# First attention of a two-layer decoder: projections and rotations by pairs of heads, three score banks, norm copies and transposes at another place in the slot

### What does this kernel compute?

```python
def _L0_attn_ref(x, Wq, Wk, Wv, Wo, omega, mu_raw, sigma_raw, ...):
    ...
    def cproj(W):
        z = x @ W
        D = W.shape[1] // 2
        zc = jax.lax.complex(z[..., :D], z[..., D:])
        return zc.reshape(B_, N_, H_, DH_)
    q, k, v = (cproj(Wq), cproj(Wk), cproj(Wv))
    om = jnp.concatenate([omega, -omega], axis=-1)
    ang = t[:, None, None] * om[None]
    phase = jax.lax.complex(jnp.cos(ang), jnp.sin(ang))
    qr = q * phase[None]
    kr = k * phase[None]
    ...
    E = jnp.exp(jnp.clip(-mu[:, None, None] * dt[None], MIN_EXP, 0.0))
    s = jnp.einsum('bihd,bjhd->bhij', qr, jnp.conj(kr)).real
    qn = (q.real ** 2 + q.imag ** 2).sum(-1).transpose(0, 2, 1)
    kn = (k.real ** 2 + k.imag ** 2).sum(-1).transpose(0, 2, 1)
    ...
    maha = jnp.maximum(qn[..., None] + (E * E)[None] * kn[:, :, None, :] - 2.0 * E[None] * s, 0.0) / V[None]
    logits = coef * jnp.log1p(maha / nu[None, :, None, None]) - 0.5 * DH_ * jnp.log(V)[None]
    logits = jnp.where(causal[None, None], logits, -jnp.inf)
    A = jax.nn.softmax(logits, axis=-1)
    out = jnp.einsum('bhij,bjhd->bihd', A.astype(v.dtype), v)
    ...
```

### What does the change do?

Two heads share a projection: slot 2p projects the queries of heads 2p and 2p+1, slot 2p+1 their keys, with the real parts of both heads in one tile and the imaginary parts in another. VectorE multiplies each of the two tiles by cosine and by sine over all 128 partitions; GpSimd subtracts and adds. The tables of cosine and sine hold 8 pairs instead of 16 heads. The norms of a pair are summed, copied and transposed together. The scores of a pair are taken in one slot of two, with 64 rows of partitions for each head, into two of three score banks. The logits of a head come before the distance of the next one in VectorE's slot, the copies of the norms stand at the front of ScalarE's slot, and the pipeline is one slot longer.

```diff
+PR = H0 // 2
...
+        turned = [wk[4:8], [table_space[:, H0 * N + i * W:H0 * N + (i + 1) * W] for i in range(4)]]
...
-        DRAIN = H0 + 1
+        DRAIN = H0 + 2
...
+        def score_bank(h):
+            return bank[4 + h % 3]
+
         def prob_T_bank(h):
 
-            return 6 if h < H0 - 5 else (h - (H0 - 5)) % 2
+            return 2 if h < H0 - 5 else (h - (H0 - 5)) % 2
...
# VectorE
                 if s < H0:
-                    for i, sm, dn in ((0, q_proj, q_parts), (2, k_proj, k_parts)):
-                        if i and rotated:
-                            rotated()
-                        src = bank[i // 2]
-                        if s > 0:
-                            dve.wait_ge(qk_rot, tally(g, d, 2 * H0, 2 * s - 1 + i // 2))
-                        dve.wait_ge(sm, n(s + 1))
-                        v.tensor_tensor(rows(wk[i]), rows(src), bc_h(cosT, s), ALU.mult)
-                        for o, p in half:
-                            last = v.tensor_tensor(rows(wk[i + 1][o]), rows(src[p]),
-                                                   sinT[o, s].unsqueeze(1).broadcast_to([DH0, GB, N]), ALU.mult)
-                        last.then_inc(dn, 1)
-                h = s - 2
...
+                    if s > 0:
+                        dve.wait_ge(qk_rot, tally(g, d, 2 * H0, 2 * s))
+                    dve.wait_ge(re_proj, n(s + 1))
+                    v.tensor_tensor(rows(wk[0]), rows(bank[0]), bc_h(cosT, s // 2), ALU.mult)
+                    v.tensor_tensor(rows(wk[1]), rows(bank[0]), bc_h(sinT, s // 2), ALU.mult).then_inc(re_parts, 1)
+                    if rotated:
+                        rotated()
+                    dve.wait_ge(im_proj, n(s + 1))
+                    v.tensor_tensor(rows(wk[2]), rows(bank[1]), bc_h(sinT, s // 2), ALU.mult)
+                    v.tensor_tensor(rows(wk[3]), rows(bank[1]), bc_h(cosT, s // 2), ALU.mult).then_inc(im_parts, 1)
+                h = s - 4
...  (logits)
+                h = s - 3
...  (distance of the scores)
# ScalarE
+                i = s - 1
+                p = (s - 3) // 2
+                if s % 2 == 1 and 0 <= p < PR:
+                    act.wait_ge(norms, tally(g, d, PR, p + 1))
+                    fn(nrm[:, p % 2], ...
+                if 0 <= i < H0 and i % 2 == 1:
+                    square(i)
+                h = s - 5
...  (exponentials)
+                if 0 <= i < H0 and i % 2 == 1:
+                    act.wait_ge(norm_sums, n(i + 1))
+                    fn(norm_rows[:].rearrange("p t n -> p (t n)"), bank[3][:, 0:2 * N], ACT.Copy).then_inc(norm_sums_sb, 1)
+                if 0 <= i < H0 and i % 2 == 0:
+                    square(i)
...  (copies of values and of transposed probabilities, logarithm)
# GpSimd
+                    re, im = turned[s // 2 % 2][2 * (s % 2):2 * (s % 2) + 2]
+                    pool.wait_ge(im_parts, n(s + 1))
+                    if s >= 4:
+                        pool.wait_ge(score, n(2 * (s // 2 - 2) + 2))
+                    q.tensor_tensor(re[:], wk[0][:], wk[2][:], ALU.subtract).then_inc(qk_rot, 1)
+                    q.tensor_tensor(im[:], wk[1][:], wk[3][:], ALU.add).then_inc(qk_rot, 1)
# TensorE
+            def project(s, g, d):
...
+                w = res[("wq0", "wk0")[s % 2]]
+                if s > 0:
+                    pe.wait_ge(re_parts, n(s))
+                mm(bank[0][:], w[:, s // 2 * 2], x_T[:]).then_inc(re_proj, 1)
+                if s > 0:
+                    pe.wait_ge(im_parts, n(s))
+                mm(bank[1][:], w[:, s // 2 * 2 + 1], x_T[:]).then_inc(im_proj, 1)
...
-            def scores_of(h, g, d):
+            def scores_of(p, g, d):
...
+                qk = turned[p % 2]
+                S = [score_bank(2 * p), score_bank(2 * p + 1)]
+                pe.wait_ge(diag_done, n(2 * p + 1))
+                if p >= 1:
+                    pe.wait_ge(logits, n(2 * p - 1))
+                mm(S[0][:], dec[:, 2 * p], wk[22][:], stop=False)
                 for b in range(GB):
-                    last = mm(rows(S)[:, b], rows(wk[4 + h % 2])[:, b], rows(wk[6 + h % 2])[:, b],
-                              start=False)
-                last.then_inc(score, 1)
+                    for c in range(2):
+                        for u in range(2):
+                            ur = slice(DH0 * u, DH0 * u + DH0)
+                            last = mm(rows(S[u])[:, b], rows(qk[c][ur])[:, b], rows(qk[2 + c][ur])[:, b],
+                                      start=u == 1 and b == 0 and c == 0, stop=u == 0)
+                            if u == 0 and b == GB - 1 and c == 1:
+                                last.then_inc(score, 1)
+                pe.wait_ge(diag_done, n(2 * p + 2))
+                mm(S[1][:], dec[:, 2 * p + 1], wk[10][:], start=False).then_inc(score, 1)
...
                 pe.wait_ge(prob, n(h + 1))
-                if 0 < h < H0 - 5:
-                    pe.wait_ge(prob_T_sb, n(h))
+                if h < H0 - 5:
+                    pe.wait_ge(v_sb, n(h + 2))
...
-                for s in range(H0 + 7):
+                for s in range(H0 + 8):
...
                     if heads and s < H0:
-                        queries_of(s, g, d)
-                        keys_of(s, g, d)
+                        project(s, g, d)
...
+                    if heads and s % 2 == 0 and 0 <= s - 1 < H0:
+                        norm_sums_of(s - 1, g, d)
                     if heads and 0 <= s - 6 < H0:
-                        transpose_probs(s - 6, g, d)
-                    if heads and 0 <= s - 1 < H0:
+                        values_of(s - 6, g, d)
+                    if heads and 0 <= s - 8 < H0 - 1:
+                        add_head(s - 8, g, d)
+                    if heads and s % 2 == 1 and 0 <= (s - 3) // 2 < PR:
+                        scores_of((s - 3) // 2, g, d)
+                    if heads and 0 <= s - 7 < H0:
+                        transpose_probs(s - 7, g, d)
+                    if heads and s % 2 == 0 and 0 <= (s - 2) // 2 < PR and s >= 2:
+                        norms_of((s - 2) // 2, g, d)
+                    if heads and s % 2 == 1 and 0 <= s - 1 < H0:
                         norm_sums_of(s - 1, g, d)
...
```

More of the change, by code:

```diff
@@ L87, in decoder @@
         sgn, top_rows, low_rows, ones_col = (cols[:, i:i + 1] for i in range(4))
[L88 removed]
+        pair_cols = cols[:, 40:72]
         head_mask1 = cols[:, 8:16]
@@ L96, in decoder @@
         table_space = sb("table_space", 128, 6 * H0 * N)
-        cosT, sinT, dec, dec_inv, wgt, bias_t = (
-            table_space[:, i * H0 * N:(i + 1) * H0 * N].rearrange("p (h n) -> p h n", h=H0) for i in range(6))
+        cosT, sinT = (table_space[:, i * PR * N:(i + 1) * PR * N].rearrange("p (h n) -> p h n", h=PR) for i in range(2))
+        dec, dec_inv, wgt, bias_t = (
+            table_space[:, i * H0 * N:(i + 1) * H0 * N].rearrange("p (h n) -> p h n", h=H0) for i in range(2, 6))
+        turned = [wk[4:8], [table_space[:, H0 * N + i * W:H0 * N + (i + 1) * W] for i in range(4)]]
         x5T_all, x5_all = (table_space[:, i * G * W:(i + 1) * G * W].rearrange("p (g n) -> p g n", g=G)
@@ L115, in decoder @@
         q_scale = sb("q_scale", 128, 1)
-        ang, turns, red = (work[:, i * W:(i + 4) * W].rearrange("p (h n) -> p h n", h=H0) for i in (12, 16, 20))
+        ang, turns, red = (work[:, i * W:(i + 2) * W].rearrange("p (h n) -> p h n", h=PR) for i in (12, 16, 20))
         x_row, x_T, ctx_T = sb("x_row", 128, GB, D), sb("x_T", 128, W), sb("ctx_T", 128, W)
@@ L145, in decoder @@
         centre, centred = sb("centre", 128, GB), sem("centred")
-        half_var, root = sb("half_var", 128, GB), sb("root", 128, GB)
-        nrm = sb("nrm", 128, 2, 8)
+        half_var = sb("half_var", 128, GB)
+        nrm = sb("nrm", 128, 2, 2, 2, GB)
         norm_rows = sb("norm_rows", 128, 2, N)
@@ L390, in _ @@
             PI = 3.1415925
-            for h in range(H0):
+            for h in range(PR):
                 last = v.tensor_scalar(ang[:, h], tramp[:], res["freq"][:, h:h + 1], None, ALU.mult)
@@ L462, in inverse_root @@
             def inverse_root(n):
-                half, y, y2 = half_var[:], n.rstd[:], root[:]
+                half, y, y2 = half_var[:], n.rstd[:], n.ln[:]
                 link(v.tensor_scalar(half, n.mv[:, :, 1], 0.5, 0.5e-5, ALU.mult, ALU.add))
@@ L491, in _ @@
             bc_h = lambda t, h: t[:, h].unsqueeze(1).broadcast_to([128, GB, N])
-            half = ((slice(0, DH0), slice(DH0, 128)), (slice(DH0, 128), slice(0, DH0)))
             def attn0_slot(s, g, d, rotated=None):
                 n = lambda k: tally(g, d, H0, k)
-                h = s - 5
+                h = s - 6
                 if 0 <= h < H0:
@@ L530, in attn0_slot @@
                         dve.wait_ge(exped, n(h))
-                    link(v.scalar_tensor_tensor(rows(wk[12]), rows(bank[4 + h % 2]), coef[:, h:h + 1],
+                    link(v.scalar_tensor_tensor(rows(wk[12]), rows(score_bank(h)), coef[:, h:h + 1],
```

(119 more changed lines are left out.)

28 lines of the change are left out of this document (9 added, 19 removed).

### Where does the old version spend its time?

How to read it: one execution, slowest core, us unless ns; L and a number is a source line. 1 busy time by engine, 2 the same in 40 slices (tenths; PEclk the granted TensorE clock), 3 DMA queues, 4 the chain that set the end, 5 groups by cost and what they waited for, 6 DMA issues and landing times.

```text
span 2404.7 us, 39753 instructions
## 1 busy us (share of the span) xinstructions
PE 1926.3 (80%) x14136; PEld 1370.9 (57%) x14136; DVE 1677.4 (70%) x4073; ACT 1108.3 (46%) x3152; POOL 845.2 (35%) x775
## 2 busy tenths in 40 slices
PE   2786598878896798778887889689878889775698
PEld 1465357645684467645674568446764568563355
DVE  8895895669846894679566983779476965613355
ACT  2462265435652465346643565246533664232243
POOL 0552463226521561327321651246232742111000
PEclk7997799889996999899997999799988999687799
DMA  4000011302040012101040203001220104061000
GB/s 138 3 1 10 13 58 33 98 10 71 1 126 14 17 55 92 48 11 61 6 125 10 71 1 121 19 15 57 74 66 10 62 6 124 4 227 43 9 14 23
DMA packets 72747, 117.09 MB, mean 49 GB/s; under 512 B 7822, under 2 KB 46870, under 8 KB 72038
## 3 DMA queue, kind: packets, MB, share of 16 engines
q1 hardware_dynamic: 67014, 101.42, 13.1%
q0 software_dynamic: 5536, 13.12, 1.8%
HBM read 95.18 MB, written 18.81 MB: 47 GB/s over the span
## 4 chain that ended last, share of the span: by engine, by line
DVE 38%; PE 36%; issue 12%; POOL 6%; ACT 5%; DMA 2%; SPq 1%; DVEq 0%; POOLq 0%; ACTq 0%
PE bank L1391 33%; DVE work L513 11%; DVE bank L522 5%; DVE work L531 3%; DVE work L511 3%; ACT work L984 3%; POOL hid L1299 2%; DVE max L826 2%; PE bank L1395 2%; POOL work L1279 1%; ACT act_row L984 1%; POOL work L1274 1%; DMA y_sorted<-y_quad 1%; DVE acc L732 1%; DMA hid<-y_sorted,slot_id 1%
## 5 line engine op out<-in xcount | busy, mean ns | idle before, releaser
L1391 PEld LDWEIGHTS bank<-work 128*128 128x128 f32 (+2 forms) x5152 | 391.6, 203 | 185.1 <-issue 183.8
L1391 PE MATMUL bank<-work 128*128 128x128 f32 (+2 forms) x5152 | 423.3, 312 | 68.5 <-DVE max L826 41.5
L984 ACT ACTIVATE work<-bank 128x512 f32<-128x512 f32 (+1 forms) x560 | 246.8, 517 | 320.5 <-PE bank L1391 265.2
L513 DVE TENSOR_TENSOR work<-bank,table_space 64x512 f32<-64x512 f32 x512 | 352.2, 688 | 6.8
L1267 POOL TENSOR_TENSOR work<-work 128x512 f32<-128x512 f32 x128 | 163.4, 1276 | 354.4 <-DVE work L513 254.0
L984 ACT ACTIVATE work<-work 128x512 f32<-128x512 f32 (+1 forms) x338 | 196.6, 618 | 140.2 <-DVE work L601 72.2
L984 ACT ACTIVATE work<-work,negmax 128x128 f32<-128x128 f32 x512 | 199.1, 390 | 100.2 <-DVE negmax L533 100.2
L1274 POOL TENSOR_TENSOR work<-sb_ident,nrm 128x512 f32<-128x512 f32 x128 | 133.0, 1039 | 272.4 <-ACT nrm L984 272.4
L1391 PE MATMUL bank<-work,table_space 128*128 128x512 f32 x256 | 140.4, 630 | 89.9 <-DVE negmax L533 59.4
L984 ACT ACTIVATE hid<-bank,w_ring 128x128 f32<-128x128 f32 x480 | 136.0, 369 | 147.1 <-PE bank L1391 147.0
L511 DVE TENSOR_TENSOR work<-bank,table_space 128x512 f32<-128x512 f32 x256 | 173.9, 679 | 29.5 <-POOL work L1279 18.4
(11 more groups left out here) (292 smaller groups left out, 3338.7 us busy)
## 6 DMA issues: line engine op xcount, KB each, us to landing
w_ring<-in_w_routed SPq DMA_DIRECT2D x120, 514.0 KB, 4.6
x_quad<-x_sorted SPq DMA_DIRECT2D x24, 256.0 KB, 2.9
y_sorted<-y_quad SPq DMA_DIRECT2D x24, 256.0 KB, 4.4
x_T<-in_x_T POOLq DMA_DIRECT2D x9, 256.0 KB, 3.0
x_row<-in_x_row POOLq DMA_DIRECT2D x9, 256.0 KB, 4.0
ctx_T<-in_ctx_T SPq DMA_DIRECT2D x8, 256.0 KB, 2.7
work<-in_ctx_row SPq DMA_DIRECT2D x8, 256.0 KB, 3.0
out<-act_row SPq DMA_DIRECT2D x8, 256.0 KB, 2.3
```

The lines of the kernel that those rows point to most:

```text
L513: last = v.tensor_tensor(rows(wk[i + 1][o]), rows(src[p]), sinT[o, s].unsqueeze(1).broadcast_to([DH0, GB, N]), ALU.mult)
L984: return nc.scalar.activation(o, i, f, **k)
L1391: return nc.tensor.matmul(o, l, r, start=start, stop=stop, skip_group_check=True)
```

### How long did it take before?

| | |
|---|---|
| profiled execution, time | 2406.48 us |
| profiled execution, span | 2404.7 us |
| TensorE matmul busy | 1926.3 us, 80% |
| VectorE busy | 1677.4 us, 70% |
| ScalarE busy | 1108.3 us, 46% |
| GpSimd busy | 845.2 us, 35% |
| chain that ended last | VectorE 38%, TensorE 36%, issue 12%, GpSimd 6%, ScalarE 5% |

### Did it help?

The edit cost 0.86% of the run time.

The changed kernel took 2423.81 us (median of 4, 2420.80 to 2428.21), the kernel before 2403.73 us beside it: a ratio of 1.0086, 95% interval 1.0060 to 1.0113. It is slower by 20 us, where 2350 us had been predicted.

The account below looks back on a forecast made before the run. VectorE was taken to bound the steady slots before the change and TensorE after it. 2406 - 63 (slots) + 16 (filling and draining) - 9 (smaller tables) = 2350 us, range 2298 to 2402.

Parts of the forecast that it names:

- VectorE sets the slot and loses 1.38 us of work: First attention's steady slots: VectorE fills 7.57 of 7.59 us; 1.38 us of multiplications leave, so it needs about 6.2 us.
- Products over 64 rows overlap in pairs, so the strongest way to a slower end would be that they don't, at 2435 us: Pair's scores on TensorE: overlap adds little; otherwise 2.1 us more a pair, near 7.8 us a slot; slower overall 0.09.
- A slot of 7.0 to 7.2 us because TensorE becomes the bound: First attention's steady slots: with VectorE relieved, TensorE's roughly 7.0 us of work bounds; 7.0 to 7.2 us expected, not 6.2.
- a chain of about 14 us over two slots: From one slot's logarithm through squares, exponentials, values' copy, transposes, projections and scores to VectorE's next work on scores.
- Saved in the slots: 63 us: First attention: 0.5 us saved for each of 128 heads, 63 us in all.
- One more slot of filling and draining, 2 us a group, 16 us in all: First attention's longer pipeline: one extra slot in each of 8 groups, estimated at 2 us each, adds 16 us.
- The smaller tables save about 9 us before the first projection: Before the first projection: angle tables half as large, a pass over 2048 columns taking 2.29 us; about 9 us saved.

### Why was the prediction wrong?

**The main cause.** A slot here is the time from one head's logits to the next head's; a pair is two slots, a shorter and a longer one. The change does shorten the steady slot of the first attention, from 7.59 to 6.92 us. But only 12 slots of a group run steadily, which saves 12 x 0.67 = 8.0 us a group, and the longer pipeline of pairs costs 7.8 us a group to fill and drain. Of the 74 us between the 2350 us predicted and the 2424 us measured, 46 are filling and draining (62 us instead of 16) and 26 the scatters of rows that GpSimd issues, 3.7 us more in 7 of the 8 groups. These scatters decide whether the change ends faster or slower. Two measurements show it. With half the heads left out of both kernels, the changed kernel took 1982.4 us and the kernel before 1910.6 us: 72 us slower instead of 20, so more slots mean gain and the price is fixed. With the scatters alone moved from slots 3, 4, 5 and 6 to slots 3, 5, 7 and 9, the changed kernel took 2392.8 us, a ratio of 0.9957 (0.9940 to 0.9974) to the kernel before: faster.

Point by point:

- *VectorE sets the slot and loses 1.38 us of work.* Right. Six instructions became four of 0.68 us, and VectorE's busy time fell by 229 us.

- *Products over 64 rows overlap in pairs, so the strongest way to a slower end would be that they don't, at 2435 us.* By the prediction's own terms that end comes to 2406 + 0.21 x 128 + 16 - 9 = 2440 us. Right that they overlap: the 32 records of a pair take 2.06 us at full clock, 64 ns each, half of the 131 ns of a record over 128 rows (8 in 1.05 us). The slower end came another way. The Trainium skill, TensorE: Matmul & The Clock Gate, Part 3, says that weight loads overlap matmuls in flight only when their row groups differ; the alternating halves of this kernel are such a case, and the 64 ns agree.

- *A slot of 7.0 to 7.2 us because TensorE becomes the bound.* The size was near (6.92 us), the first reason wrong. With three quarters of the products for the values left out, an estimated 0.79 us of TensorE's work a slot, a pair of slots stayed at 13.85 us. What holds it is a loop through four engines. The prediction named a chain of about 14 us over two slots beside TensorE, but through squares, exponentials and the copy of the values, which are not on this loop, so its length came out near by luck. The loop is the logarithm and the copy of the norms on ScalarE (0.58 and 0.18 us), one diagonal on GpSimd (1.04), on TensorE the decayed norms, the scores, the second head's decayed norms, transposes, norm sums and a projection (1.13, 2.06, 1.12, 0.60, 0.64, 0.99), then VectorE's four products, logits and distance (2.6, 1.4, 1.8), and the logarithm again. These records add up to 14.1 us, and as they overlap a little, the loop takes 13.85 us from start to start. It is read from the waits; only that the values' products are not on it was tried.

- *Saved in the slots: 63 us.* The sum came out right by chance: 0.5 us x 128 heads was forecast, and 0.67 us x 12 slots x 8 groups = 64 us is what the traces show. The heads that fill and drain the pipeline save nothing.

- *One more slot of filling and draining, 2 us a group, 16 us in all.* This is the step that failed: the 2 us were an estimate that named no row, and they measured 7.8 us a group, 62 us if every group pays it. That is 3.25 us more until the first logits, 2.35 us in the first long pair (5.58 + 10.62 us against 13.85), and 3.80 - 1.63 = 2.2 us at the end. The extra stage costs not work but waiting, and the clock that TensorE loses behind a wait: it stands idle for 4.62 us ahead of the second pair's scores, and the scores then take 3.29 us instead of 2.06. The 2.35 us of the first long pair come with the clock (granted clock 1.00 is 2.4 GHz, 0.50 is 1.2 GHz). With the scatters moved to slots 3, 5, 7 and 9, TensorE waits 3.5 us at this place in six groups. In four of them the granted clock behind the wait is 0.50 to 0.53 and the slot lasts 10.55 to 10.59 us; in two it is 1.00, the slot lasts 7.92 and 7.93 us, and the pair is no longer than a steady one. What keeps the clock up in those two is open. It fell in the filling as well: behind a wait of 4.16 us it was 0.72 from 797 to 803 us, where the kernel before kept 1.00 up to its first logits; how much of the 3.25 us that is wasn't tried.

- *Scatters: not in the prediction at all.* They stood in the loop over the slots that the change touches, on an engine that was busy 35% of the time. Before, GpSimd worked 4.6 us of a slot of 7.59, and with its scatters moved to slots 4, 6, 8 and 10 the kernel before took 2403.96 us, a ratio of 1.0000. After, the two diagonals of a pair stand in one slot right behind the even slot's scatters, and TensorE waits for them. Two scatters hold GpSimd for 2.4 us (1.01 + 0.97 us and 0.45 us ahead of them), and the second long slot of a group lasts 11.92 us; with the scatters moved out of the slot ahead it lasts 8.25 us, 3.67 us less. Of these, 2.06 us are TensorE's longer wait (3.91 us against 1.85) and 1.60 us its slower products behind it (decayed norms and scores, 4.79 us against 3.19), at a granted clock of 0.66 from 834 to 839 us, partly its level of 1.2 GHz. With the scatters in slots 4, 6, 8 and 10 the changed kernel took 2461.4 us.

- *The smaller tables save about 9 us before the first projection.* Right: it starts at 41.5 us instead of 49.5 us.

The sum as measured: -64 in the steady slots, -8 before the first projection, +62 for filling and draining, +26 for the scatters (7 x 3.7; moving them gave 31, which takes in the two groups whose clock stayed up) gives +16 us, against 18.3 us between the two profiled spans. One other item is of the size of that difference: in the sixth group of the changed kernel the stretch from the experts' first product to the next projection took 130.5 us against 124.4 and 125.0 in its neighbours, at a granted clock of 0.79 where they had 0.85 and 0.86. Why the clock was lower in that one wasn't tried.

### What carries over to other kernels?

A gain for each steady slot has to be multiplied by the slots that are steady, and set against the waits, not the work, that a longer pipeline adds to each filling and draining, with the clock that TensorE loses behind them; with 16 heads in 8 groups the two were equal. When the leading engine gets faster, list what the idle engines do in program order ahead of the work that now stands on the path, such as DMA issues: an engine busy 35% of the time held up all others here. And move such work to the slot where that engine waits; one edit of three lines turned 2423.8 us into 2392.8 us.

### What did the runs show of the hardware that was not expected?

A short wait of TensorE could cost more than its length. After idle stretches of 3.5 to 4.6 us, in each long slot shown of the changed kernel and of the same group with the scatters moved to slots 3, 5, 7 and 9, the next 32 records over 64 rows took 3.2 to 3.7 us instead of 2.06 us. In the latter run the wait was shorter (3.52 us against 4.62), but the scores took longer (3.74 us against 3.29), so that the slot hardly changed (10.56 us against 10.62). But the loss did not follow every such wait: in the last two groups of that run the wait was 3.52 and 3.53 us, the granted clock stayed at 1.00 behind it, and the records of the first took 2.06 us. The Trainium skill, TensorE: Matmul & The Clock Gate, HAM oscillation, describes a clock that falls at each wait on DMA; here the waits are for GpSimd, the granted clocks of 0.66 and 0.51 behind them agree, and the two groups whose clock stayed at 1.00 do not.

Issuing an indirect scatter of 128 rows occupied GpSimd for 1.0 us, with 0.15 to 0.30 us ahead of it.
